# One-core graph network kernel: column 0 loaded unchecked, some tiles marked by ScalarE and checked late, the norm of x in two parts

### What is the reference?

```python
# layer 0
h = relu(layernorm(x))
x1 = swish((adj @ h) @ W0 + b0)
x2 = swish((adj @ x1) @ W0 + b0)
x = x + x2
# layer 1
h = relu(layernorm(x))
a_hat = adj + eye
d = sum(a_hat, axis=1) ** -0.5
out = x + ((a_hat * d[:, None] * d[None, :]) @ h) @ W1.T + b1
```

### Which lines change?

Nine of the sixteen tiles of column 0, the odd tiles of column 1 and one in four of columns 2 to 4 are marked by ScalarE (a multiplication by 16) and no longer by VectorE. These, and all of column 0, are not counted when first loaded; the 36 tiles are loaded a second time during the third product, three per step, where ScalarE counts nonzeros and VectorE counts ones. The comparison moves from step 3 to step 13 of the 16 of the third product. Scales of x are worked out for 16 and 48 blocks in place of 16, 16 and 32. x and the output lie partition-major in memory, so that a partition's part is contiguous; the weights are loaded by ScalarE's queue. The 18 small operations of the feature scales are spread over nine tiles.

```diff
-NORM_PARTS = [16, 16, 32]
+NORM_PARTS = [16, 48]
+X_LOADS = [16, 16, 32]
 H_PART = 8
...
+ACT_MARKED = [0, 1, 2, 3, 4, 7, 9, 11, 13] + [TC + i for i in range(1, TC, 2)] + [g for g in range(2 * TC, 5 * TC) if g % 4 == 3]
+LATE = list(range(TC)) + ACT_MARKED[9:]
+LATE_STEP = 3
+H_BEFORE = {1: (0, 1), 4: (2,), 5: (3, 4), 8: (5,), 10: (6,), 12: (7,)}
...
     adj_t = adj.rearrange("(t p) n -> t p n", p=P)
-    x_v = x.rearrange("(j p) d -> p j d", p=P)
-    out_v = out.rearrange("(j p) d -> p j d", p=P)
+    x_v = x.rearrange("p (j d) -> p j d", d=D)
...
 
+        def late_slot(e):
...
-            load_x(0, NORM_PARTS[0], x_in[0])
+            load_x(0, X_LOADS[0], x_in[0])
             load_tile(0)
-            sp.dma_start(w_sb[:, 0:D], w0).then_inc(w_in, 16)
-            sp.dma_start(w_sb[:, D:2 * D], w1t).then_inc(w_in, 16)
-            sp.dma_start(b_sb[:, 0:D], b0.to_broadcast([P, D])).then_inc(w_in, 16)
-            sp.dma_start(b_sb[:, D:2 * D], b1.to_broadcast([P, D])).then_inc(w_in, 16)
-            load_x(NORM_PARTS[0], NORM_PARTS[1], x_in[1])
+            load_x(X_LOADS[0], X_LOADS[1], x_in[1])
             load_tile(1)
+            load_x(X_LOADS[0] + X_LOADS[1], X_LOADS[2], x_in[2])
             load_tile(2)
-            load_x(NORM_PARTS[0] + NORM_PARTS[1], NORM_PARTS[2], x_in[2])
             load_tile(3)
             for g in range(RING, NC * TC):
-                sp.wait_ge(marked, g - RING + 1)
-                sp.wait_ge(counted, g - RING + 1)
+                had = g - RING
+                if had in ACT_MARKED:
+                    sp.wait_ge(act_marked, act_marked_upto(had))
+                else:
+                    sp.wait_ge(marked, marked_upto(had))
+                if had not in LATE:
+                    sp.wait_ge(counted, signed_upto(had))
...
-                sp.dma_start(b3(half(xch, par)), xn_v[:, n * CB:(n + 1) * CB, :]).then_inc(xch_in[par], 16)
+            def load_node(n):
+                sp.dma_start(b3(half(xch, n % 2)), xn_v[:, n * CB:(n + 1) * CB, :]).then_inc(xch_in[n % 2], 16)
+
+            for n in range(2):
+                sp.wait_ge(xn_ready, NC - 1 + n)
+                sp.wait_ge(xn_out[0], 16 * NC // 2)
+                sp.wait_ge(xn_out[1], 16 * NC // 2)
+                load_node(n)
+            sp.wait_ge(nT_ready, 2 * NC)
+            for n in range(NC - 2):
+                for e in range(n * LATE_STEP, min((n + 1) * LATE_STEP, len(LATE))):
+                    if e >= 2:
+                        sp.wait_ge(late_counted, e - 1)
+                        sp.wait_ge(late_ones, e - 1)
+                    sp.dma_start(late_slot(e), adj_t[LATE[e], :, :]).then_inc(late_in[e % 2], 16)
+                sp.wait_ge(out_ready, n + 1)
+                load_node(n + 2)
...
+                    if g in ACT_MARKED:
+                        pe.wait_ge(act_marked, act_marked_upto(g))
+                    else:
+                        pe.wait_ge(marked, marked_upto(g))
...
+            act.dma_start(w_sb[:, 0:D], w0).then_inc(w_in, 16)
+            act.dma_start(w_sb[:, D:2 * D], w1t).then_inc(w_in, 16)
+            act.dma_start(b_sb[:, 0:D], b0.to_broadcast([P, D])).then_inc(w_in, 16)
+            act.dma_start(b_sb[:, D:2 * D], b1.to_broadcast([P, D])).then_inc(w_in, 16)
+
+            def act_mark(g):
+                act.wait_ge(tile_in[g % RING], 16 * (g // RING + 1))
+                if g >= MARK_RING:
+                    act.wait_ge(tile_mm, g - MARK_RING + 1)
+                    act.wait_ge(pack4_ready, (g - MARK_RING) // GT + 1)
+                nc.scalar.mul(mark_tile(g), slot(g), MARK).then_inc(act_marked, 1)
+
             def make_h(part):
...
-                    if g > 0:
-                        act.wait_ge(counted, g)
-                    nc.scalar.activation(unused[:, :], slot(g).bitcast(U32), ACT.Sign,
-                                         accum_out=nz_count[:, g:g + 1]).then_inc(counted, 1)
+                    if g in ACT_MARKED:
+                        act_mark(g)
+                    for part in H_BEFORE.get(g + 1, ()):
+                        make_h(part)
+                    if g not in LATE:
+                        act.wait_ge(tile_in[g % RING], 16 * (g // RING + 1))
+                        if signed_upto(g) > 1:
+                            act.wait_ge(counted, signed_upto(g) - 1)
+                        nc.scalar.activation(unused[:, :], slot(g).bitcast(U32), ACT.Sign,
+                                             accum_out=nz_count[:, g:g + 1]).then_inc(counted, 1)
                     if c >= 1 and i == SUMS_OUT_AFTER:
                         sums_out(c - 1)
...
                 if n > 0:
                     store_out(n - 1)
+                for e in range(n * LATE_STEP, min((n + 1) * LATE_STEP, len(LATE))):
+                    act.wait_ge(late_in[e % 2], 16 * (e // 2 + 1))
+                    act.wait_ge(counted, SIGNED)
+                    if e > 0:
+                        act.wait_ge(late_counted, e)
+                    nc.scalar.activation(unused[:, :], late_slot(e).bitcast(U32), ACT.Sign,
+                                         accum_out=nz_count[:, LATE[e]:LATE[e] + 1]).then_inc(late_counted, 1)
             store_out(NC - 1)
...
-            def norm(sems, arrived, part, a, n, scale):
+            def block_stats(a, n):
+                for j in range(a, a + n):
+                    last = nc.vector.bn_stats(stats[:, j * 6:j * 6 + 6], node_b[:, j * D:(j + 1) * D])
+                return last
+
+            def scales_of(sems, part, a, n, scale):
                 stat, step, ready = sems
                 s = slice(a, a + n)
...
+            def feature_scales(step):
+
+                link = chain(dve, bound_step, step)
+                newton = (step - 3) % 3
...
+                    link(nc.vector.tensor_scalar(wsq, wsum_ps, 1e-30, None, ALU.add))
+                elif step == 1:
...
-            first_norm(0)
+            first = (ln_stat, ln_step, ln_ready)
+            dve.wait_ge(x_in[0], 16)
+            block_stats(0, 16).then_inc(ln_stat, 1)
+            scales_of(first, 0, 0, 16, H_SCALE)
+            dve.wait_ge(x_in[1], 16)
+            block_stats(16, 16)
+            dve.wait_ge(x_in[2], 16)
+            block_stats(32, 4)
+            h_low(0)
+            block_stats(36, 14)
+            h_low(1)
+            block_stats(50, 14).then_inc(ln_stat, 1)
+            scales_of(first, 1, 16, 48, H_SCALE)
 
             for c in range(NC):
                 for i in range(TC):
                     g = c * TC + i
                     r = g // GT
-                    mark(g)
-                    if c == 0 and i % 2 == 0:
+                    if g not in ACT_MARKED:
+                        mark(g)
+                    if c == 0 and i % 2 == 0 and i >= 4:
                         h_low(i // 2)
-                    if c == 0 and i in (1, 3):
...
-                    if c == 1 and i == 3:
-                        feature_scales()
-                    if c == 1 and i == 9:
+                    if c == 1 and i < 9:
+                        feature_scales(2 * i)
+                        feature_scales(2 * i + 1)
...
+            def late_check(n):
+                for e in range(n * LATE_STEP, min((n + 1) * LATE_STEP, len(LATE))):
+                    dve.wait_ge(late_in[e % 2], 16 * (e // 2 + 1))
+                    if e > 0:
+                        dve.wait_ge(late_ones, e)
+                    nc.vector.tensor_scalar(late_junk, late_slot(e), 1.0, None, ALU.is_equal, ALU.add,
+                                            accum_out=late_one[:, e:e + 1]).then_inc(late_ones, 1)
+
...
             def compare_counts():
-                dve.wait_ge(counted, NC * TC)
+                dve.wait_ge(late_counted, len(LATE))
+                dve.wait_ge(late_ones, len(LATE))
                 link = chain(dve, flag_step, 0)
                 link(nc.vector.tensor_reduce(nz_chunk[:, :], nz_count[:, :].rearrange("p (c i) -> p c i", i=TC), AX.X, ALU.add))
                 dve.wait_ge(counted16, NC)
-                link(nc.vector.tensor_tensor(differ[:, :], nz_chunk[:, :], one_count[:, :], ALU.not_equal))
+                link(nc.vector.tensor_tensor(differ[:, 0:NC], nz_chunk[:, :], one_count[:, :], ALU.not_equal))
+                done = 0
+                for of in (nz_count[:, 0:TC], nz_count[:, TC:2 * TC].rearrange("p (i s) -> p i s", s=2)[:, :, 1],
+                           nz_count[:, 2 * TC:5 * TC].rearrange("p (i s) -> p i s", s=4)[:, :, 3]):
+                    n = of.shape[1]
+                    link(nc.vector.tensor_tensor(differ[:, NC + done:NC + done + n], of, late_one[:, done:done + n], ALU.not_equal))
+                    done += n
                 nc.vector.tensor_reduce(flag_f[:, :], differ[:, :], AX.X, ALU.max).then_inc(differ_ready, 1)
...
+                    late_check(k - NC)
                     prepare_out(k - NC)
-                if k == NC + 3:
+                if k == NC + 13:
```

(106 more changed lines are left out.)

### Where does the old version spend its time?

The page is one execution under the profiler, slowest core; times in us unless marked ns, Lnnn a source line. Parts: engine busy times, 40 slices in busy tenths (PEclk is TensorE's granted clock), DMA queues, the critical chain, the costliest instruction groups (busy, mean ns, idle before and its releaser), DMA issues.

```text
span 1467.3 us, 18073 instructions
## 1 busy us (share of the span) xinstructions
PE 1390.1 (95%) x6598; PEld 651.3 (44%) x6598; DVE 964.8 (66%) x2271; ACT 628.5 (43%) x751; POOL 34.3 (2%) x30
## 2 busy tenths in 40 slices
PE   1577999999999999999999999999999999999998
PEld 0233444444444444444444444445444444444444
DVE  5999999999988877777767577778333333333331
ACT  4888887888777676575572022222000000000000
POOL 0100000000000000000000011010000000000000
PEclk9889999999999999999999999999999999999999
DMA  8789999999999888788871012121100000000000
GB/s 293 271 338 400 408 407 403 402 403 407 414 393 349 352 343 346 307 339 319 324 285 67 23 51 64 59 65 36 37 22 15 15 24 21 15 22 22 15 15 23
DMA packets 77164, 297.70 MB, mean 203 GB/s; under 512 B 5648, under 2 KB 38928, under 8 KB 44304
## 3 DMA queue, kind: packets, MB, share of 16 engines
q1 hardware_dynamic: 58304, 284.71, 49.7%
q10 hardware_dynamic: 18768, 11.80, 2.5%
HBM read 284.69 MB, written 11.80 MB: 202 GB/s over the span
## 4 chain that ended last, share of the span: by engine, by line
PE 79%; DVE 9%; DMA 8%; issue 2%; ACT 2%; SPq 0%; POOL 0%; DVEq 0%; ACTq 0%
PE acc_ps L553 20%; PE acc_ps L552 20%; PE acc_ps L493 10%; PE acc_ps L494 10%; DMA ring<-adj 8%; PE early_ps L466 6%; PE early_ps L465 6%; PE z_ps L448 3%; DVE marks L790 3%; PE kept_ps L474 2%; PE kept_ps L475 2%; ACT unused L661 1%; DVE count_a L825 1%; DVE stats L769 1%; ACT node_b L622 1%
## 5 line engine op out<-in xcount | busy, mean ns | idle before, releaser
L661 ACT ACTIVATE unused<-ring 128x2048 uint8<-128x2048 uint32 x256 | 488.6, 1909 | 112.7 <-DMA ring<-adj 100.4
L493 PE MATMUL acc_ps<-marks,node_a 128*128 128x512 fp8e4 x1024 | 394.7, 385 | 69.6 <-DVE node_a L783 48.9
L494 PE MATMUL acc_ps<-marks,node_a 128*128 128x512 fp8e4 x1024 | 394.4, 385 | 1.7 <-issue 1.7
L553 PE MATMUL acc_ps<-ring,node_a 128*128 128x512 fp8e4 x1024 | 388.1, 379 | 0.0
L552 PE MATMUL acc_ps<-ring,node_a 128*128 128x512 fp8e4 x1024 | 388.1, 379 | 0.0
L790 DVE TENSOR_SCALAR marks<-ring 128x2048 uint8<-128x2048 f32 x256 | 314.7, 1229 | 71.1 <-DMA ring<-adj 43.1
L317 DVE TENSOR_SCALAR ring<-bits 128x256 uint32<-128x256 uint32 (+1 forms) x784 | 160.4, 280 | 239.9 <-PE acc_ps L553 239.8
L493 PEld LDWEIGHTS acc_ps<-marks,node_a 128*128 128x128 f16 x1024 | 101.4, 99 | 208.0 <-issue 95.2
L702 ACT ACTIVATE nT<-acc_ps 128x512 f32<-128x512 f32 x16 | 9.6, 598 | 423.7 <-PE acc_ps L553 423.7
L465 PE MATMUL early_ps<-marks,node_b 128*128 128x512 fp8e4 x416 | 157.7, 379 | 0.0
L466 PE MATMUL early_ps<-marks,node_b 128*128 128x512 fp8e5 x416 | 157.7, 379 | 0.0
(11 more groups left out here) (111 smaller groups left out, 919.1 us busy)
## 6 DMA issues: line engine op xcount, KB each, us to landing
ring<-adj SPq DMA_DIRECT2D x256, 1024.0 KB, 7.4
xch<-x SPq DMA_DIRECT2D x16, 256.0 KB, 2.8
xn_scratch<-xnew ACTq DMA_DIRECT2D x16, 256.0 KB, 2.3
xch<-xn_scratch SPq DMA_DIRECT2D x16, 256.0 KB, 2.8
out<-xnew ACTq DMA_DIRECT2D x16, 256.0 KB, 2.3
part_scratch<-stage ACTq DMA_DIRECT2D x13, 256.0 KB, 4.9
marks<-part_scratch SPq DMA_DIRECT2D x13, 256.0 KB, 3.0
b_sb<-b SPq DMA_DIRECT2D x2, 64.0 KB, 7.8
```

Source lines behind the costliest of these rows:

```text
L493: nc.tensor.matmul(acc_ps[c % 2][:, :], hi_of(node_a16, j), byte, start=(j == 0), stop=False)
L494: last = nc.tensor.matmul(acc_ps[c % 2][:, :], lo_of(node_a16, j), byte, start=False, stop=(j == NB - 1))
L553: last = nc.tensor.matmul(into[:, :], lo_of(node, j), byte.bitcast(low), start=False, stop=closes)
L661: nc.scalar.activation(unused[:, :], slot(g).bitcast(U32), ACT.Sign, accum_out=nz_count[:, g:g + 1]).then_inc(counted, 1)
```

### How fast was the old version?

| | before |
|---|---|
| median of 3 runs | 1471.1 us |
| profiled execution | 1469.2 us, its span 1467.3 us |
| granted TensorE clock, mean | 0.988 |
| PE / DVE / ACT busy | 95% / 66% / 43% |
| tile loads | 256 of 1024 KB |
| HBM read | 284.69 MB |

### Did it help?

Run time went down by 1.5%.

| | before | after |
|---|---|---|
| median | 1470.6 us (4 runs, 1468.8 to 1472.0) | 1448.9 us (4 runs, 1447.7 to 1449.9) |
| ratio | 1 | 0.9853, 95% interval 0.9836 to 0.987 |
| profiled span | 1467.3 us | 1444.7 us |
| granted TensorE clock, mean | 0.988 | 0.996 |
| HBM read | 284.69 MB | 322.44 MB |

The kernel is 21.7 us faster.

What follows compares the result with a forecast made beforehand. Matrix loads were taken to bound the first three or four columns, TensorE the rest. About 19 us from column 0 and perhaps 3 from column 1 sum to 22 us, giving 1449 us, range 1442 to 1458.

Steps and rivals of the forecast that it cites:

- The bound: First three or four columns: matrix loads set the pace, losing 11.8 MB or 29 us at full rate, the most winnable.
- Column 0 ends 19 us earlier, by ScalarE's work: Column 0: ScalarE's work falls from 58 us to 42 us, the start comes earlier, so the column ends about 19 us earlier.
- The shares of the sum: Whole gain: about 19 us from column 0 and perhaps 3 us from column 1, together 22 us.
- 3 us to column 1: Column 1: VectorE loses 8 marks of 1.23 us and the scales block is spread, giving perhaps 3 us.
- The start 7 us earlier: Column 0: TensorE starts at 26.8 us because ScalarE's features wait behind a count; the start should be 7 us earlier.
- Some 4 us of waiting for the scales of 48 blocks: Column 0: ScalarE gives back some 4 us of its saving while waiting for the scales of the 48 blocks.
- The late checks: Late steps: 36 times 1.23 us, 44 us, more VectorE work and 36 MB of loads, with no stall expected.
- The rival of 3.7 us of stall a step: 12 late steps: VectorE waits for the third tile, unpacking lags, TensorE loses 44 us, giving 1493 us; chance of slower 0.04.

### Why was the prediction right in its sum, and where its steps were not?

The main cause is shown: in column 0 the loads waited for slots that two busy engines, VectorE and ScalarE, freed late, and the change relieves both. It accounts for about half of the gain. With the whole schedule of column 0 put back the kernel took 1458.9 us, against 1448.9 after the change and 1470.6 before; the rest lies in columns 1 to 4 and in the layout of x. Relieving one engine alone gives half of that or nothing. With the 16 counts of column 0 given back to ScalarE, which keeps its nine marks, the kernel took 1469.2 us; from 36.7 to 73.4 us ScalarE was busy for 36.3 us, and the queue that issues the loads waited for its counts alone. With column 0 as before in all but the counts it took 1453.4 us; there VectorE was busy for 36.0 us, and the queue waited for its marks alone.

Two things were not put back alone. One is the queue of the weights. The other is TensorE's granted clock, which rose with the change, from 0.89 to 0.95 up to the end of column 0. TensorE was busy there for 40.5 of 89.4 us before and 37.4 of 72.0 us after, so by estimate the clock can explain at most 3.1 of the 17.4 us that column 0 gained.

- **The bound.** The prediction held that loads set the pace in the first columns, that they lost at most 29 us there, and that nothing would be taken or given behind them. Right: 20.8 of the 22.7 us by which the kernel after is ahead are there after column 1, and behind the last product of the stage that reads the matrix 668.8 us remain before and 668.9 us after.
- **Column 0 ends 19 us earlier, by ScalarE's work.** Column 0's sum was copied out 17.4 us earlier, at 72.0 us. ScalarE's part was right in kind. The step left out VectorE, which was the busier of the two: before the change, from 36.7 to 73.4 us, the queue that issues the loads waited 24.2 us for VectorE's marks and 5.8 us for ScalarE's counts. With the counts gone and nothing else done in column 0 the sum was copied at 79.1 us. The marks given to ScalarE and the new order of norm and x supply the other 7 us, and are not told apart.
- **The shares of the sum.** The prediction gave 19 us to column 0's schedule and 3 us to column 1, nothing to the layout of x. Put back one at a time, column 0's schedule was worth 10.0 us of the kernel, columns 1 to 4 were worth 4.7 and the layout 3.6, in sum 18.3 of 21.7 us (by the ratios to the kernel before, 11.0, 5.9 and 4.9, in sum 21.8). So column 0's schedule was priced nearly twice too high, and the layout was the term that failed by being left out. In the one trace of the kernel with the old layout, of an execution 4.6 us slower than its median, the third part of x came 5.3 us later, and TensorE's start with it. That the sum came out at 22 us is luck in part: the omitted term and the larger one for column 1 made good what column 0 lacked.
- **The start 7 us earlier.** TensorE started 3.9 us earlier, at 22.9 against 26.8 us. ScalarE did begin the features 8 us sooner, but the low half of them waits on VectorE behind statistics of the third part of x, which came at 20.7 us. The start was not what counted: with only the counts of column 0 taken away TensorE started at 18.8 us, and column 0 still ended 7.1 us later than in the kernel after.
- **Some 4 us of waiting for the scales of 48 blocks.** It was one wait of 6.1 us. With the scales in three parts, still ahead of the marks, the kernel took 1445.4 us, so the norm in two parts took most likely 2 to 4 us of the gain.
- **The late checks.** The prediction priced the 36 comparisons at 44 us of VectorE, 1.23 us each, which is the price of a mark. They cost 82.3 us, 2.29 us each, and VectorE waited another 96.5 us for their loads. That they would cost TensorE nothing was right: VectorE's idle time behind TensorE fell from 239.9 to 90.1 us, and TensorE was busy for all of the 340 us from 1000 to 1340 us, in which the checks lie. The rival of 3.7 us of stall a step did not occur.

On the wrong price: the Trainium skill's VectorE: DVE Perf Modes, section Side-by-side: where the cycles go for N=2048 bf16, gives about 1224 ns for 2048 elements at two a cycle and about 2293 ns at one. The mark at 1226 ns and the comparison with a sum at 2285 ns, both on float32, lie on these two figures, so the form with the sum seems to run at one a cycle; that is inferred from the two times.

On the layout: the Trainium skill's DMA: Bandwidth & Descriptors, section Specifications, puts the smallest transfer for full rate at 512 B, which is a row of x. The traces speak against it: with x in such rows the core got 268 GB/s in the first 20 us at a DMA share of 0.83, and 279 at 0.84 before the change; with x in longer runs it got 341 at 0.90. The stretch also holds tiles of the matrix, so the rate of the rows by themselves was not measured.

### What carries over to other kernels?

Where two engines read every slot of a ring, moving work between them pays only to the point where the other one fills; look at the busy share of both in the stall's own stretch before and after. Work without an early consumer, here a check whose answer is needed only at the end, can go to a stage whose engines wait for something else, even if it must be loaded again: 36 MB and 151 us of two engines' time cost nothing here. And a total that comes out right says little on its parts: undo them one at a time.

### What did the runs show of the hardware that was not expected?

A comparison on VectorE that also sums its output took 2285 ns for 128x2048 values, the mark, a comparison that doesn't, 1226 ns. ScalarE's marking took 1892 to 1911 ns, as its count does (1909 ns, and 186 ns for the read of the sum), so a mark moved there costs about 1.6 times as much as on VectorE.

With x in rows of 512 B its first 1 MB was there at 8.79 us, with longer runs at 6.06 us, though the bytes were the same. In the kernel before, also with rows of 512 B, it was there at 6.98 us; what makes the 1.8 us between these two kernels was not tested, so the rows alone are not shown to cost 2.7 us.
